# Ten dense tiles per step instead of eight, 46 steps instead of 51, and five edge-network groups moved beside the degree count

**Trace summary.** How to read it: one execution, slowest core, us unless ns; L and a number is a source line. 1 busy time by engine, 2 the same in 40 slices (tenths; PEclk the granted TensorE clock), 3 DMA queues, 4 the chain that set the end, 5 groups by cost and what they waited for, 6 DMA issues and landing times.

```text
span 2475.8 us, 45098 instructions
## 1 busy us (share of the span) xinstructions
PE 1899.7 (77%) x12986; PEld 1660.6 (67%) x12986; DVE 1345.5 (54%) x3666; ACT 932.1 (38%) x1399; POOL 1283.7 (52%) x1252
## 2 busy tenths in 40 slices
PE   4478887788788748787778777788877877777886
PEld 3366666666677637776667666676776767676775
DVE  9744454454454435555555555555555555555557
ACT  0233333333343433333333333333343333333334
POOL 8655555555555354454555555555555555555550
PEclk9988888888988868888888888888888888888888
DMA  2222222222222264444444444444444444444442
GB/s 71 76 71 69 78 73 72 73 77 72 70 78 69 88 159 116 117 122 119 120 121 122 120 124 121 121 121 123 121 122 122 121 122 122 121 122 122 123 124 81
DMA packets 177651, 259.22 MB, mean 105 GB/s; under 512 B 80694, under 2 KB 91757, under 8 KB 177436
## 3 DMA queue, kind: packets, MB, share of 16 engines
q0 software_dynamic: 51840, 132.72, 19.2%
q1 hardware_dynamic: 120008, 120.99, 17.3%
q10 hardware_dynamic: 5716, 4.55, 0.6%
HBM read 235.32 MB, written 22.79 MB: 104 GB/s over the span
## 4 chain that ended last, share of the span: by engine, by line
PE 42%; another core or an unknown queue 26%; issue 13%; ACT 8%; DVE 6%; POOL 2%; ACTq 1%; DVEq 1%; SPq 0%; DMA 0%; POOLq 0%
PE bank L964 19%; PE bank L946 7%; PE bank L974 6%; ACT hid L787 4%; PE bank L1007 4%; PE bank L948 3%; POOL rel L623 2%; PE bank L1000 2%; ACT xsplit L779 2%; DVE xsplit L1321 1%; PE bank L1103 1%; ACT bank L771 1%; DVE red L1521 1%; ACT w_sb L805 1%
## 5 line engine op out<-in xcount | busy, mean ns | idle before, releaser
L668 POOL DMA_INDIRECT arena<-kv_d,idx x808 | 802.1, 993 | 755.1 <-DVE late L1536 519.9
L964 PEld LDWEIGHTS bank<-w,hid 128*128 128x128 f32 x6464 | 896.0, 215 | 133.0 <-issue 111.2
L964 PE MATMUL bank<-w,hid 128*128 128x128 f32 x6464 | 915.3, 299 | 86.1 <-issue 84.0
L787 ACT ACTIVATE hid<-bank,b 128x512 f32<-128x512 f32 x808 | 501.7, 686 | 932.5 <-remote 548.1
L668 POOL DMA_INDIRECT arena<-xs_d,idx x408 | 397.0, 973 | 340.7 <-PE bank L974 203.1
L946 PE MATMUL bank<-xsplit,w_hi 128*128 128x512 f32 x808 | 398.6, 505 | 167.6 <-ACT hid L787 129.3
L1516 DVE TENSOR_TENSOR late<-late,bank 128x512 f32<-128x512 f32 x151 | 103.1, 683 | 449.8 <-remote 440.0
L946 PEld LDWEIGHTS bank<-xsplit,w_hi 128*128 128x128 f32 x808 | 181.6, 225 | 239.2 <-ACT hid L787 152.7
L974 PE MATMUL bank<-onehot,late 128*128 128x126 f32 x1616 | 259.8, 292 | 72.6 <-issue 62.1
L1321 DVE TENSOR_TENSOR xsplit<-xraw,xsplit 64x256 fp32r<-64x256 f32 x808 | 287.7, 413 | 8.2 <-issue 2.0
L974 PEld LDWEIGHTS bank<-onehot,late 128*128 128x128 f32 x1616 | 213.3, 197 | 95.3 <-issue 85.5
(11 more groups left out here) (144 smaller groups left out, 1402.5 us busy)
## 6 DMA issues: line engine op xcount, KB each, us to landing
late<-relrow_d SPq DMA_DIRECT2D x103, 256.0 KB
xraw<-in_rad_t SPq DMA_DIRECT2D x205, 128.0 KB
xraw<-in_sph_t SPq DMA_DIRECT2D x410, 64.0 KB
w_sb<-w_d SPq DMA_DIRECT2D x52, 256.0 KB
w_d<-w_sb SPq DMA_DIRECT2D x51, 256.0 KB
arena<-kv_d,idx POOLq DMA_INDIRECT x808
arena<-xs_d,idx POOLq DMA_INDIRECT x408
qwin<-q_d SPq DMA_DIRECT2D x101, 31.5 KB
```

Source lines behind the costliest of these rows:

```text
L668: pool.indirect_dma_start(gath[:, k, t * width:(t + 1) * width], None, table, bass.IndirectOffsetOnAxis(ap=idx[:, pair.slot(4), j * TILES ...
L787: act.activation(hid[:, s.slot(2), c, :], hid_ps[s.sub(4, c, 4 * s.total).slot(len(hid_ps))][:, :], ACT.Silu, bias=b0[:, c:c + 1]).then_in ...
L964: mm = pe.matmul(w_ps[:, t * D:(t + 1) * D], hid[:, b, c, t * P:(t + 1) * P], w1[:, c, :], start=False, stop=(c == 3), skip_group_check=True)
```

**Timings so far.**

| what | before |
|---|---|
| median of three runs | 2481.91 us |
| the profiled execution | 2477.65 us |
| its span | 2475.8 us |
| granted TensorE clock, mean of the span, as a share of full speed | 0.863 |
| TensorE matmuls busy in the span | 1899.7 us (77%) |
| first network matmul of sweep 1 starts | 94.89 us |
| TensorE busy from 250 to 400 us (in sweep 1) | 121.98 of 150.00 us at a clock of 0.86 |
| TensorE busy from 25 to 75 us (degree count) | 27.62 of 50 us at a clock of 1.00 |
| first layer of the network, 300 to 800 us (35 groups) | 73.5 + 38.1 us busy |
| matmul of the bias, f32, 2 rows, 512 columns | 2.07 us for its two records |

**Reference program.**

```python
# layer 0: graph convolution, degrees counted over src
deg = segment_sum(ones_like(src), src, N)
dis = where(deg > 0, rsqrt(deg), 0)
x = layernorm(x + segment_sum((dis[src] * dis[dst])[:, None] * (x @ weight)[src], dst, N) + bias)
# layer 1: attention, with a two-part network on the features of each edge
w_ij = silu(e64 @ rad_w0 + rad_b0) @ rad_w1 + rad_b1 + silu(e32 @ sph_w0 + sph_b0) @ sph_w1 + sph_b1
q, k, v = (x @ wq)[dst], (x @ wk)[src], (x @ wv)[src]
alpha = (q * w_ij * k).reshape(-1, 8, 16).sum(-1) / 4 * edge_weight[:, None]
x = layernorm(x + segment_sum(alpha[..., None] * v, dst, N) / 16)
```

**Modification.** Sweep 1 has 46 steps. The tiles of the five pairs that drop out become dense ones: 440 dense tiles in 44 steps of ten, in five batches of two. The counted spans are 176 receivers wide instead of 144. The five network groups that lost their step are computed ahead, in f32 from the unsplit inputs: two of them between the steps of the degree count, the rest behind it and partly behind the check. VectorE makes the one-hots of a batch with one tensor_tensor per table on two tiles at once, from bf16 digits stored twice, in place of two tensor_scalar per table. ScalarE, and no longer GpSimd, clears acc and count. The digits of the degree count have their own memory, and the scaled nodes are stored from SyncE's queue.

```diff
-UNROLL1, LAST1 = 8, 8
+UNROLL1, LAST1 = 8, 3
 UNROLL2, LAST2 = 4, 4
 CHUNK = 4
 LO = P
 NARROW = 12
 KEY0 = 128
-WIDE = 144
+WIDE = 176
 SPAN = 4
-BATCHES = 4
+BATCHES = 5
...
-    SPANS = (UNITS + 1) // SPAN
-    COLS1 = UNITS * 2 * TILES
+    UNITS1 = UNITS - AHEAD
+    SPANS = UNITS1 // SPAN + 1
+    COLS1 = UNITS1 * 2 * TILES
     DENSE = COLS - COLS1
+    DENSE_STEPS = UNITS1 - 2
+    assert DENSE == DENSE_STEPS * DENSE_TILES
     KEYS = NB * NARROW
-    LEN, LEN1 = SPAN * 2 * TILES, FIRST * 2 * TILES
+    LEN, LEN1 = SPAN * DENSE_TILES, FIRST * DENSE_TILES
...
-        low_f = sb("low_f", [P, DENSE])
+        low2 = sb("low2", [P, DENSE, 2], BF16)
+        key2 = sb("key2", [P, DENSE, 2], BF16)
         iota_key = sb("iota_key", [P, KEYS], BF16)
-        low_hot = sb("low_hot", [P, 2 * TILES, LO], BF16)
-        key_hot = sb("key_hot", [P, 2 * TILES, KEYS], BF16)
+        low_hot = sb("low_hot", [P, DENSE_TILES, LO], BF16)
...
+        ahead_ps = bank[2], bank[3], bank[5], bank[6]
...
+        ahead_slots = 2, 0, 1, 2, 1
...
+            def load_ahead(r):
+                edge, k = 4 * (UNITS1 + r) * GE, ahead_slots[r]
+                if ahead_round(r) > 1:
+                    last = max(u for u in range(r) if ahead_slots[u] == k)
+                    sp.wait_ge(mlp0.s_l1, 4 * last + 4)
+                sp.dma_start(xraw[:, k, 0, :], rad_t[:, edge:edge + GE]).then_inc(mlp0.s_x[k], 16)
+                for j in range(2):
+                    sp.dma_start(xraw[j * SPH:(j + 1) * SPH, k, 1, :], sph_t[:, edge:edge + GE]).then_inc(mlp0.s_x[k], 16)
+
+            for r in range(3):
+                load_ahead(r)
             sp.wait_ge(s_const, 5)
             sp.dma_start(iota_part[0:QROWS, :], iota_row[0:1, :, :].rearrange("o n t -> o (n t)")).then_inc(s_part, 16)
+            load_ahead(3)
+            xs_rows = xs_d.rearrange("(b p) f -> p b f", p=P)
+            for j in range(2):
+                sp.wait_ge(s_pre, PRE.xs + j)
+                sp.dma_start(xs_rows[:, XS_DVE[j]:XS_DVE[j + 1], :],
+                             xs_sb[:, XS_DVE[j]:XS_DVE[j + 1], :]).then_inc(s_xs, 16)
+                sp.wait_ge(s_xsa, XS_ACT[j + 1] - XS_ACT[0])
+                sp.dma_start(xs_rows[:, XS_ACT[j]:XS_ACT[j + 1], :],
+                             xs_sb[:, XS_ACT[j]:XS_ACT[j + 1], :]).then_inc(s_xs, 16)
+            load_ahead(4)
             sp.wait_ge(s_pre, PRE.passes)
             n_pass1, n_pass2 = passes(sp, 1), passes(sp, 2)
 
...
+                if s.before(2):
+                    last = max(r for r in range(AHEAD) if ahead_slots[r] == s.c)
+                    sp.wait_ge(mlp0.s_l1, 4 * last + 4)
...
-            pool.memset(acc[:, :], 0.0).then_inc(s_fill, 1)
-            pool.memset(count[:, :], 0.0).then_inc(s_fill, 1)
...
+            act.wait_ge(s_const, 6)
+            for own in (acc, count):
+                act.activation(own[:, :], ones[:, 0:1].to_broadcast([P, own.shape[1]]), ACT.Copy,
+                               scale=0.0).then_inc(s_fill, 1)
             act.wait_ge(s_wts, WEIGHTS)
             act.activation(w0_hi[:, :, :], w0_raw[:, :, :], ACT.Copy).then_inc(s_whi, 1)
             act.activation(wqkv[:, 0:D], wqkv[:, 0:D], ACT.Copy, scale=1.0 / (HD ** 0.5 * AVG_NEIGHBORS)).then_inc(s_whi, 1)
+
+            def silu_ahead(r):
+                for c in range(4):
+                    act.wait_ge(mlp0.s_l1, 4 * r + c + 1)
+                    if c == 0 and r >= 2:
+                        act.wait_ge(mlp0.s_w, r - 1)
+                    act.activation(hid[:, r % 2, c, :], ahead_ps[c][:, :], ACT.Silu, bias=b0[:, c:c + 1]).then_inc(mlp0.s_silu, 1)
+
+            def keep_ahead(r):
+                act.wait_ge(mlp0.s_w, r + 1)
+                if r >= 2:
+                    act.wait_ge(s_wstore0[r % 2], 16 * (r // 2))
+                act.activation(w_sb[:, r % 2, :], bank[7][:, :], ACT.Copy).then_inc(s_wcopy0, 1)
+                act.wait_ge(s_wcopy0, r + 1)
+                act.dma_start(w_d[(UNITS1 + r) * P:(UNITS1 + r + 1) * P, :], w_sb[:, r % 2, :]).then_inc(s_wstore0[r % 2], 16)
+
+            silu_ahead(0)
+            silu_ahead(1)
+            keep_ahead(0)
             act.wait_ge(s_pre, PRE.deg)
             act.activation(dinv[:, :], dinv[:, :], ACT.Sqrt).then_inc(s_degp, 1)
             act.wait_ge(s_pre, PRE.dinv)
             for b in range(XS_ACT[0], NB):
                 act.activation(xs_sb[:, b, :], nodes[:, b, :], ACT.Copy, scale=dinv[:, b:b + 1]).then_inc(s_xsa, 1)
-            xs_rows = xs_d.rearrange("(b p) f -> p b f", p=P)
-            for j in range(2):
-                act.wait_ge(s_pre, PRE.xs + j)
-                act.dma_start(xs_rows[:, XS_DVE[j]:XS_DVE[j + 1], :],
-                              xs_sb[:, XS_DVE[j]:XS_DVE[j + 1], :]).then_inc(s_xs, 16)
-                act.wait_ge(s_xsa, XS_ACT[j + 1] - XS_ACT[0])
-                act.dma_start(xs_rows[:, XS_ACT[j]:XS_ACT[j + 1], :],
-                              xs_sb[:, XS_ACT[j]:XS_ACT[j + 1], :]).then_inc(s_xs, 16)
-            act.activation(low_f[:, :], half_i[:, 0, :], ACT.Copy).then_inc(s_cast, 1)
+            silu_ahead(2)
+            act.wait_ge(s_pre, PRE.half)
+            act.activation(low2[:, :, :], half_i[:, 0, :].unsqueeze(2).to_broadcast([P, DENSE, 2]), ACT.Copy).then_inc(s_cast, 1)
             act.activation(hi8[:, :], half_i[:, 1, :], ACT.Copy, scale=float(NARROW)).then_inc(s_cast, 1)
-            act.activation(table[:, :], b0[:, 0:1], ACT.Silu).then_inc(s_table, 1)
...
+            def layer1_ahead(r, c):
+                k, m, cols = ahead_slots[r], c // 2, slice((c % 2) * P, (c % 2) * P + P)
+                rows = slice(0, SPH if m else RAD)
+                if c == 0:
+                    pe.wait_ge(mlp0.s_x[k], 48 * ahead_round(r))
+                if r >= 1:
+                    pe.wait_ge(mlp0.s_silu, 4 * (r - 1) + c + 1)
+                pe.matmul(ahead_ps[c][:, :], w0_raw[rows, m, cols], xraw[rows, k, m, :],
+                          start=True, stop=True).then_inc(mlp0.s_l1, 1)
+
+            def layer2_ahead(r, c):
+                pe.wait_ge(mlp0.s_silu, 4 * r + c + 1)
+                if c == 0:
+                    if r >= 1:
+                        pe.wait_ge(s_wcopy0, r)
+                    pe.matmul(bank[7][:, :], ones[0:2, :], b1_wide, start=True, stop=False, skip_group_check=True)
+                for t in range(TILES):
+                    mm = pe.matmul(bank[7][:, t * D:(t + 1) * D], hid[:, r % 2, c, t * P:(t + 1) * P], w1[:, c, :],
+                                   start=False, stop=(c == 3), skip_group_check=True)
+                if c == 3:
+                    mm.then_inc(mlp0.s_w, 1)
+
+            run_steps(pe, DEG_LOOP, count_src)
             pe.wait_ge(s_wts, WEIGHTS)
             pe.wait_ge(s_const, 8)
+
+            def first_two(at):
+
+                if at < 8:
+                    layer1_ahead(at // 4, at % 4)
+                else:
+                    layer2_ahead(at // 4 - 2, at % 4)
+
+            for c in range(DEG_LOOP, DEG_STEPS):
+                count_src(Step(c, total=DEG_STEPS))
+                turn, place = divmod(c - DEG_LOOP, 3)
+                if place < 2 and turn < 7:
+                    first_two(2 * turn + place)
+            first_two(14)
+            first_two(15)
+            for c in range(4):
+                layer1_ahead(2, c)
             pe.matmul(bank[4][:, :], ones[0:2, :], b1_wide, start=True, stop=True).then_inc(s_bias, 1)
             pe.wait_ge(s_pre, PRE.viol)
             pe.matmul(bank[0][:, 0:1], ones[:, :], small[:, 2:3], start=True, stop=True).then_inc(s_viol, 1)
-
+            for r in range(3, AHEAD + 1):
+                for c in range(4):
+                    if r < AHEAD:
+                        layer1_ahead(r, c)
+                for c in range(4):
+                    layer2_ahead(r - 1, c)
...
-                dense = not s.is_last()
+                dense = not s.is_last(2)
                 if s.before(1):
                     layer1(s, mlp1)
                 else:
                     pe.wait_ge(s_wcopy, s.tick)
-                if not dense:
+                if s.is_last():
                     pe.wait_ge(s_acc1, s.tick)
                     sum_span(s.span(SPANS), (s.p + 1) * (DENSE // 2))
                 if dense:
                     count_batch(s, 0)
+                if not s.is_last():
                     layer1(s + 1, mlp1)
+                if dense:
                     count_batch(s, 1)
                 if s.c % SPAN == SPAN - 1:
                     pe.wait_ge(s_acc1, s.tick)
                     sum_span(s.span(SPANS) - 1, s.sub(BATCHES, 0, DENSE // 2).tick)
-                layer2(s, mlp1, w1_ps[0])
+                layer2(s, mlp1, w1_ps[0], range(2))
                 if dense:
                     count_batch(s, 2)
+                layer2(s, mlp1, w1_ps[0], range(2, 4))
+                if dense:
+                    count_batch(s, 3)
                 sum1(s)
                 if dense:
```

(132 more changed lines are left out.)

3 lines of the change are left out of this document (removed).

**After the run.** New time over old: 1.0046, so close to no change.

The changed kernel took 2491.28 us (median of 23 runs, 2482.8 to 2506.2) where the kernel before took 2479.3 us (median of 23): the ratio is 1.0046, with a 95% interval of 1.0031 to 1.006. It is slower by half a per cent, where 2440 us had been predicted. Its profiled execution took 2486.55 us, with a span of 2484.7 us.

A forecast was written before the change was run, and what follows sets the result against it. TensorE was taken to set the pace in sweep 1. From 2482 us, 46 less for sweep 1 and 6 more for its later start gave 2442 us; predicted 2440 us, range 2418 to 2462.

The forecast's parts named there:

- Everything behind it is untouched.: After the start of sweep 1, beyond the changed parts: claimed no change in time, so no term in the sum.
- A shorter sweep 1, 46 us less: Sweep 1: five steps go, the other 46 grow to 15.0 us each, making 690 us against 736.
- Seven us won at the head of the prelude: Prelude: VectorE's first mask no longer runs beside GpSimd's clearing of count, so the degree count starts 7 us earlier.
- Sweep 1 begins 6 us later: Prelude's end: TensorE's layers ahead, about 20 us, plus 3 us of splitting where 12 passed, against 5 us won before.
- The rival: Sweep 1: new one-hots stretch gathers from 0.97 to 1.9 us, step over 15.9 us, time 2485 us; called unlikely, slower 0.04.

**Why the prediction was wrong.**

The main cause: VectorE's loop of sweep 2 had moved in the program, and at each turn it stood still twice for instructions. Its body of 312 instructions is the same before and after, but the code in front of it is 325 instructions shorter in the changed program (VectorE runs 581 fewer, of which 4 x 64 are the four repeats of sweep 1's loop, 450 instructions for 514). At a turn the first pause comes behind the branch and the second one two instructions later. At the turn at 1205.76 us they are 3.18 and 3.13 us, where the kernel before has 0.32 and 0.08 at the same instructions; over the ten turns they add up to 61.7 us for 3.8. An iteration takes 129.7 us instead of 122.9 (medians), and from the first turn to the last the changed kernel took 63.1 us more. With 16 small instructions more at the head of VectorE's program and everything else as changed, the pauses were gone and the kernel took 2427.8 us instead of 2491.3 (ratio to before 0.9783). With 187 more in the kernel before, which puts its loop 512 places behind that of the changed kernel, it took 2556.3 us for 2486.3 on the same chip, with the same 129.7 us an iteration.

The Trainium skill, in "Runtime: NRT & Kernel Launch", section "Instruction fetch mechanics", says that instructions come in blocks of 16 KiB, 256 instructions, that an engine other than TensorE holds two of them, and that a taken branch to a block outside this window stalls for its fetch. The runs agree with the stall: a body of 312 pauses or doesn't by its place alone, and two places 512 apart behave alike. With the size of a block they do not agree. Each packet of the queue q14 has 8,192 bytes, and VectorE ran 122 and 136 instructions between one packet and the next (1213.1, 1254.5 and 1312.4 us), so here a block is some 128 instructions.

Read so, the first pause fetches the block with the loop's first two instructions, and the second one the block behind it, for which two instructions leave no time. An estimate from these numbers says why the place decides: placed as in the changed kernel the 312 instructions touch four blocks (2 + 128 + 128 + 54), and 16 places further on only three. How many blocks VectorE keeps was not measured apart. That a place with more instructions ahead of the boundary costs only one pause was not tried.

Point by point:

- "Everything behind it is untouched." This is the step that failed. Its operations were untouched, their addresses weren't: from the last copy of sweep 1 to the end the kernel took 61.8 us longer. The rows of before could have raised the question: the kernel before has 57 packets on instruction queue q14, and in its trace they recur all through sweep 1, whose VectorE loop is larger (514 instructions, with a pause of 3.1 to 3.2 us at each turn), and are missing in sweep 2.
- A shorter sweep 1, 46 us less. Right in kind and too small. It was 14.31 us a step against a forecast of 15.0, so 45 intervals take 644 us where 50 took 722, 78 us less. The prices of the added load were about right (0.24 us a count matmul; the sums over wider spans cost 19% more for 22%), though from 300 to 800 us TensorE was busy for only 11.8 us a step and not for 12.6; some records of the count matmuls are missing there, 318 for some 350. What was under-rated is the new one-hots, which were only to give "some" of the idle time back. With the old ones put back a step takes 15.00 us instead of 14.40 and the kernel 28.0 us more, so VectorE's masks do set a part of a step that looked like TensorE's alone.
- Seven us won at the head of the prelude. Right: the first mask on VectorE takes 0.58 us instead of 7.97 once GpSimd doesn't clear count beside it, and with the groups ahead left out the check comes at 75.32 us instead of 82.61.
- Sweep 1 begins 6 us later: 5 us won before the check, and 23 us of work (20 of layers, 3 to split the next inputs) behind it, where 12 had passed. It was 24.8 us by the first copy to w_sb, and 30.7 us by the first network matmul (125.62 for 94.89 us), behind which the first step got 5.9 us shorter. With the five groups left out the first copy came at 101.6 us instead of 138.3, and the kernel took 39.4 us less. Two terms were mis-sized. First, the groups beside the degree count were taken to cost nothing, but the count's last steps waited for them: the check comes at 84.82 us with them and 75.32 without, where the kernel before has 82.61. Second, from the check to the first network matmul it took 40.8 us and not 23. About 10 us of the difference are the clock, for the layers were priced at 2.4 GHz (1 us for the bias matmul, where the table of the kernel before has 2.07 us for its two records) while from 81.5 to 98.5 us the granted clock was 0.50 (1.2 GHz): a first layer took 7.48 us there where it takes 3.89, and the three second layers took 5.77, 5.47 and 5.47 us where one at the full clock took 3.84. About 3 us are the three bias matmuls, which the sum left out, 3.93 us the wait for the copy of the group before the last, and 1.9 us a longer split of the next inputs (4.90 us idle for 3).
- The rival, that the new one-hots (a bf16 tensor_tensor on VectorE) hold GpSimd off and stretch each gather from 0.97 to 1.9 us. It didn't happen: a gather takes 981 ns for 972, although the one-hots fill 5 x 749 ns = 3.7 us of a step and not 2.5. What had suggested it is there in the prelude: GpSimd's subtraction beside the degree one-hots took 52.39 us before and 19.56 us after, and ended 2.0 and 1.5 us behind the moment when the one-hots ended (69.39 us) or first paused (38.62 us). The rival's own sum did not close either: eight gathers of 1.9 us are 15.2 us and not over 15.9.
- TensorE's clock as the cause of the slower sweep 2, which the prediction did not name. The granted clock was 0.82 there for 0.87 before, but 0.86 with 16 instructions more and the same TensorE work in the prelude and in sweep 1. The lower clock comes with the pauses.

Without the pauses the sum closes to a few us: 2482 - 78 + 25 = 2429 us, or 2433 us from the 2486.3 that the kernel before took on the chip where the kernel with 16 instructions more ran, and that kernel took 2427.8. The forecast of 2440 us would have been near that, in part by luck: it gave sweep 1 32 us too little to win and the prelude 19 us too little to lose, and the two offset each other. The mechanism it lacked cost 63.5 us.

**What to carry to other kernels.**

When a change moves the code in front of a long loop, count the loop's instructions on each engine and look at where it lies, for "everything behind is untouched" holds for work and not for addresses. The signs in a profile are idle time put down to issue just behind a loop's turn, a step that is longer by the same amount once an iteration, and packets on an instruction queue in a stretch where there were none; some instructions put where the engine waits anyway are a cheap test and a cure. Work that is moved into an idle stretch has to be priced with the clock that this stretch will be granted once it is full, and the shortest proof is a run with that work left out.

**What the runs showed of the hardware.**

- Pauses of 3.18 and 3.13 us for instructions on VectorE at a loop's turn, where there were 0.32 and 0.08 us. The same program with 16 instructions more ahead of the loop has 3.8 us of them in ten turns instead of 61.7 and took 63.5 us less, of 2491.
- Instructions came to VectorE in packets of 8,192 bytes (0.82 MB in 100 packets), one for some 128 instructions: 122 and 136 between 1213.1, 1254.5 and 1312.4 us.
- In the prelude TensorE's matmuls had two lengths although the clock column reads 1.00 throughout: eight records of a second layer took 2.08 us at 61.23 us and 1.16 us at 68.83 us. The trace's first record of the clock is at 67.8 us, and the bias matmul took 2.07 us at 59.22 us, 1.91 us at a clock of 0.50 and 1.02 us at 1.00; so the lengths ahead of the first record are those of 1.2 GHz.
- VectorE's first mask of 808 integers took 7.97 us beside GpSimd's clearing of acc and count and 0.58 us without it.
